# A graph layer on one core: edge bias seeded in PSUM, edge rows and indices laid out by the host

## The diff under test

The host pads and transposes the edge rows (`edge`, 128 x 1024 for every eight tiles), lays out `x`, `src` and `dst` by tile, and gives the first `dst` of each quad as `base`. The kernel no longer turns edge rows or indices. ScalarE writes the edge bias into one of four PSUM banks, TensorE adds the edge product onto it, and VectorE multiplies that bank by the gathered rows. The numbers 0 to 79, that the one-hot matrix is compared with, are copied once into PSUM and read there. The far check is done in three passes over one table, on VectorE in place of GpSimd.

```diff
@@ loads (sync engine; x was loaded by GpSimd, two chunks at a time)
+            def load_x(c):
+                t, n = chunk(c)
+                sp.dma_start(xt(t, n), x[:, t * D:(t + n) * D]).then_inc(x_loaded[c], 16)
...
+            sp.dma_start(dst_i[:], dst).then_inc(dst_loaded, 16)
+            sp.dma_start(base_all[:, 0:KQ], base.to_broadcast([P, KQ])).then_inc(base_loaded, 16)
...
-                sp.wait_ge(e_turned, 2 * g - 2)
-                sp.dma_start(e_sb[:, s, :].rearrange("p (c n) -> p c n", c=2),
-                             edge_attr[bass.ds(g * GE, GE), :].rearrange("(c p j) k -> p c (j k)", c=2, j=4)
+                sp.wait_ge(edge_mm, 4 * g - 4)
+                sp.dma_start(e_sb[:, s, :].rearrange("k (a e) -> k a e", a=1),
+                             edge[bass.ds(g, 1), :, :].rearrange("a k e -> k a e")).then_inc(e_loaded[s], 16)
@@ gpsimd
-            pool.wait_ge(dst_ready, 4)
-            pool.wait_ge(base_copied, 1)
...
-            pool.tensor_scalar(far[:], rel[:], 0.0, float(WIN - 1), ALU.max, ALU.min).then_inc(far_ready, 1)
...
+            pool.tensor_copy(dst_f[:], dst_i[:]).then_inc(idx_cast, 1)
+            pool.wait_ge(base_loaded, 16)
+            pool.tensor_copy(base_f[:], base_all[:]).then_inc(idx_cast, 1)
...
@@ scalar
-                nc.scalar.copy(eT_sb[:, u % 2, :, :], ps_T[u % 2][:]).then_inc(eT_ready, 1)
+            nc.scalar.copy(ps_I[:, 0:WIN], iota_w[:, 0:WIN]).then_inc(iota_shown, 1)
...
+            def seed(i, j):
+                m = 8 * i + j + 4
+                act.wait_ge(msg_ready, m - 3)
+                nc.scalar.copy(ps_E[j % 4][0:TE], bias2[0:TE, 1, :, :]).then_inc(seeded, 1)
@@ vector
-                                        iota_w[:, 0:WIN].unsqueeze(1).to_broadcast([P, 4, WIN]),
+                                        ps_I[:, 0:WIN].unsqueeze(1).to_broadcast([P, 4, WIN]),
...
-                nc.vector.tensor_tensor(msg[:, 2 * (u % 2) + r, :, :], ps_E[r][:], bias2[:, 1, :, :], ALU.add
-                                        ).then_inc(edge_added, 1)
...
-                dve.wait_ge(edge_added, m + 1)
-                nc.vector.tensor_tensor(msg[:, q, :, :], msg[:, q, :, :], gathered[:, s, 2 * q:2 * q + 2, :], ALU.mult
+                if not (isinstance(i, int) and i == 0 and u < 2):
+                    dve.wait_ge(seg_done, m - 3)
+                dve.wait_ge(edge_mm, m + 1)
+                nc.vector.tensor_tensor(msg[0:TE, q, :, :], ps_E[q][0:TE], gathered[0:TE, s, 2 * q:2 * q + 2, :], ALU.mult
                                         ).then_inc(msg_ready, 1)
@@ tensor
-                    last = nc.tensor.transpose(ps_T[u % 2][:, t, :], e_sb[:, s, j * K:(j + 1) * K], ident[:])
-                last.then_inc(e_turned, 1)
...
+                pe.wait_ge(seeded, m + 1)
                 for t in range(2):
-                    last = nc.tensor.matmul(ps_E[r][:, t, :], eT_sb[:, u % 2, 2 * r + t, :], we_sb[:],
-                                            start=True, stop=True)
+                    c = 2 * (j % 4) + t
+                    last = nc.tensor.matmul(ps_E[j % 4][0:TE, t, :], e_sb[:, (j // 4) % 2, c * TE:(c + 1) * TE], we_sb[:],
+                                            start=False, stop=True, skip_group_check=True)
...
+                for j in range(8):
+                    edge_product(i, j + 2)
+                    sum_pair(i, j)
@@ host
+    edge = edge.reshape(tiles // TPG, TPG * TE, k).transpose(0, 2, 1)
```

More of the change, by code:

```diff
@@ L23, with gnn_program @@
 import numpy as np
-def gnn_program(nc, x, src, dst, edge_attr, w_node, b_node, w_edge, b_edge, w_out, b_out, out):
+TE = 128
+TPG = 8
+QUAD = 4 * TE
+def gnn_program(nc, x, src, dst, base, edge, w_node, b_node, w_edge, b_edge, w_out, b_out, out):
     import concourse.bass as bass
@@ L36, in gnn_program @@
     P = 128
-    N, D = x.shape
-    E, K = edge_attr.shape
+    N, D = out.shape
+    G, K, GE = edge.shape
     H = D // P
     EPS = 1e-5
[L41 to L47, removed]
+    NTILE = src.shape[1]
+    KQ = base.shape[1]
     WIN = 80
-    IE = 2 * GE
+    IT = -(-KQ // 4)
+    PAIRS = 2 * KQ
     NT = -(-N // P)
@@ L55, in gnn_program @@
     NB = -(-N // BW)
[L56 to L58 removed]
+    AW = NB * BW
     NBLK = IT // 4
@@ L152, in gnn_program @@
         flag_ready = sem("flag_ready")
-        x_loaded = [sem(f"x_loaded{z}") for z in range(2)]
+        iota_shown = sem("iota_shown")
+        bank_open = sem("bank_open")
+        x_loaded = [sem(f"x_loaded{c}") for c in range(NQ)]
         stats_done = sem("stats_done")
@@ L225, in _ @@
         def _(sp):
+            def load_x(c):
+                t, n = chunk(c)
+                sp.dma_start(xt(t, n), x[:, t * D:(t + n) * D]).then_inc(x_loaded[c], 16)
+            load_x(0)
             sp.dma_start(wn_sb[:], w_node.rearrange("(h p) d -> p h d", p=P)).then_inc(wn_loaded, 16)
[L228 to L234, removed]
+            for t in range(2):
+                sp.dma_start(bias2[:, 0, t, :], b_node.rearrange("(a d) -> a d", a=1).to_broadcast([P, D])
+                             ).then_inc(bias_loaded, 16)
+            for c in range(1, 4):
+                load_x(c)
+            sp.dma_start(dst_i[:], dst).then_inc(dst_loaded, 16)
+            sp.dma_start(base_all[:, 0:KQ], base.to_broadcast([P, KQ])).then_inc(base_loaded, 16)
+            for c in range(4, 8):
+                load_x(c)
+            sp.dma_start(src_all[:], src).then_inc(idx_loaded, 16)
+            for c in range(8, NQ):
+                load_x(c)
+            for k, b in ((1, b_edge), (2, b_out)):
                 for t in range(2):
@@ L240, in _ @@
             for s in range(2):
-                sp.dma_start(e_sb[:, s, :].rearrange("p (c n) -> p c n", c=2),
[L242 to L247, removed]
-                sp.wait_ge(node_copied, v + 1)
[L249 to L254, removed]
+                sp.dma_start(e_sb[:, s, :], edge[s]).then_inc(e_loaded[s], 16)
+            for v in range(NPAIR):
+                sp.wait_ge(node_copied, v + 1)
+                sp.dma_start(rows_of(node_table, 2 * v, 2), msg[:, v % 2, :, :]).then_inc(node_stored[v % 2], 16)
             sp.wait_ge(node_copied, NPAIR + 1)
@@ L280, in _ @@
             with sp.If(flag > 0):
[L281 to L295, removed]
+                with sp.Fori(0, G) as g:
+                    with sp.Fori(0, TPG) as j:
+                        sp.wait_ge(g_go, g * TPG + j + 1)
+                        sp.dma_start(e_sb[:, 0, 0:TE].rearrange("k (a e) -> k a e", a=1),
+                                     edge[bass.ds(g, 1), :, bass.ds(j * TE, TE)].rearrange("a k e -> k a e")
+                                     ).then_inc(g_loaded, 16)
             sp.wait_ge(last_ready, 1)
@@ L327, in _ @@
                       ).then_inc(consts_set, 1)
[L330 to L338, removed]
@@ L378, in _ @@
             gather(IT - 1, 0)
-            gather(IT - 1, 1, TT)
+            gather(IT - 1, 1, 4)
             pool.wait_ge(flag_ready, 1)
@@ L390, in gather_tile, with deviation @@
                                             ).then_inc(g_rows, 16)
-                with pool.Fori(0, -(-E // P)) as tau:
-                    gather_tile(tau)
         @block.scalar
         def _(act):
-            def deviation(i, z):
-                act.wait_ge(moments_done, 2 * i + z + 1)
-                nc.scalar.activation(std[:, z, :], mv[:, z, :, 1], ACT.Sqrt, bias=eps_col[:, 0:1]).then_inc(std_done, 1)
-            def normalise(i, u):
-                v = 4 * i + u
-                z = u // 2
-                act.wait_ge(scale_ready, 2 * i + z + 1)
-                if not (isinstance(i, int) and i == FIRST):
-                    act.wait_ge(h_turned, v - 3)
-                for t in range(2):
-                    last = nc.scalar.activation(h_sb[:, z, 2 * (u % 2) + t, :], xt(2 * v + t), ACT.Relu,
-                                                bias=nmr[:, z, 2 * (u % 2) + t:2 * (u % 2) + t + 1],
-                                                scale=rstd[:, z, 2 * (u % 2) + t:2 * (u % 2) + t + 1])
+            def deviation(c):
+                act.wait_ge(moments_done, c + 1)
+                nc.scalar.activation(std[:, c % 2, :], mv[:, c % 2, :, 1], ACT.Sqrt, bias=eps_col[:, 0:1]
+                                     ).then_inc(std_done, 1)
@@ L413, in normalise, with copy_hT @@
+            def normalise(v):
+                z = (v // 2) % 2
+                act.wait_ge(scale_ready, v // 2 + 1)
+                if v >= 2:
+                    act.wait_ge(h_turned, v - 1)
+                for t in range(tiles_in(v)):
+                    col = 2 * (v % 2) + t
+                    last = nc.scalar.activation(h_sb[:, v % 2, t, :], xt(2 * v + t), ACT.Relu,
+                                                bias=nmr[:, z, col:col + 1], scale=rstd[:, z, col:col + 1])
                 last.then_inc(h_ready, 1)
-            def copy_hT(i, u):
-                v = 4 * i + u
+            def copy_hT(v):
@@ L417, in copy_hT @@
```

(245 more changed lines are left out.)

350 lines of the change are left out of this document (121 added, 229 removed).

## The computation

```python
h = jnp.maximum(_layernorm(x, axis=-1), 0.0)
node_t = h @ W_node + b_node
edge_t = edge_attr_128 @ W_edge + b_edge
messages = node_t[src] * edge_t
aggregated = jax.ops.segment_sum(messages, dst, num_segments=6250)
out = x + (aggregated @ W_out + b_out)
```

## The kernel as it stood

| | before |
|---|---|
| median of three runs | 2238.22 us |
| span of the profiled execution | 2244.4 us |
| GpSimd busy, 1646 instructions | 1674.8 us (75%) |
| TensorE busy | 1881.4 us (84%) |
| VectorE busy | 1468.7 us (65%) |
| ScalarE busy | 296.3 us (13%) |
| chain that ended last | POOL 33%, issue 26%, DMA 23%, DVE 7% |

### Profiler output for the unedited kernel

The page is one execution under the profiler, slowest core; times in us unless marked ns, Lnnn a source line. Parts: engine busy times, 40 slices in busy tenths (PEclk is TensorE's granted clock), DMA queues, the critical chain, the costliest instruction groups (busy, mean ns, idle before and its releaser), DMA issues.

```text
span 2244.4 us, 41460 instructions
## 1 busy us (share of the span) xinstructions
PE 1881.4 (84%) x11811; PEld 1556.8 (69%) x11811; DVE 1468.7 (65%) x2844; ACT 296.3 (13%) x523; POOL 1674.8 (75%) x1646
## 2 busy tenths in 40 slices
PE   5788888888888888888888888888888888888887
PEld 4676676766776776776776776766776776776776
DVE  5666666666666666666666666666666666666665
ACT  4411111111111111111111111111111111111110
POOL 4477777777777777777777777777777777777775
PEclk9899999999999999999999999999999999999998
DMA  7344544545445555555555555555555555555553
GB/s 221 107 147 146 153 150 150 154 152 152 151 155 151 151 156 150 152 154 151 151 156 152 151 155 151 150 154 152 152 154 152 152 155 151 151 153 154 152 153 97
DMA packets 149000, 339.51 MB, mean 151 GB/s; under 512 B 30158, under 2 KB 44068, under 8 KB 148782
## 3 DMA queue, kind: packets, MB, share of 16 engines
q0 software_dynamic: 79152, 217.79, 34.2%
q1 hardware_dynamic: 63574, 115.48, 15.5%
q10 hardware_dynamic: 6256, 6.03, 0.8%
HBM read 326.38 MB, written 12.80 MB: 151 GB/s over the span
## 4 chain that ended last, share of the span: by engine, by line
POOL 33%; issue 26%; DMA 23%; DVE 7%; DVEq 5%; PE 4%; POOLq 1%; ACT 0%; SPq 0%; ACTq 0%
POOL gathered L370 33%; DMA gathered<-node_table,src_stage 22%; DVE msg L636 4%; DVEq L651 4%; PE ps_E L809 1%; PE ps_E L878 1%; DMA aggT<-in_dst 1%; DVE src_stage L659 1%; PE ps_A L893 1%; DVE msg L646 1%; DVE aggT L654 1%; DVE src_stage L589 0%; DMA node_table<-msg 0%; DVEq L654 0%; DVEq L659 0%
## 5 line engine op out<-in xcount | busy, mean ns | idle before, releaser
L370 POOL DMA_INDIRECT gathered<-node_table,src_stage x1612 | 1633.1, 1013 | 507.1 <-issue 440.6
L893 PEld LDWEIGHTS ps_A<-sel,msg 128*128 128x128 f32 x6448 | 801.0, 194 | 567.8 <-DVE msg L646 544.8
L893 PE MATMUL ps_A<-sel,msg 128*128 128x80 f32 x6448 | 902.4, 284 | 307.3 <-DVE msg L646 307.1
L878 PE MATMUL ps_E<-we_sb,eT_sb 128*128 128x256 f32 x3224 | 861.4, 390 | 20.8 <-ACT eT_sb L471 20.7
L646 DVE TENSOR_TENSOR msg<-msg,gathered 128x512 f32<-128x512 f32 x806 | 558.9, 693 | 441.1 <-DMA gathered<-node_table,src_stage 433.5
L636 DVE TENSOR_TENSOR msg<-ps_E,bias 128x512 f32<-128x512 f32 x806 | 554.5, 688 | 172.1 <-PE ps_E L878 171.4
L878 PEld LDWEIGHTS ps_E<-we_sb,eT_sb 128*128 128x128 f32 x3224 | 559.8, 193 | 69.2 <-DVE msg L636 23.3
L471 ACT COPY eT_sb<-ps_T 128x512 f32<-128x512 f32 x403 | 235.6, 585 | 1721.2 <-PE ps_T L866 1721.2
L866 PE MATMUL ps_T<-ident,e_sb 128*128 128x128 f32 x1612 | 245.4, 275 | 0.0
L654 DVE TENSOR_TENSOR aggT<-aggT,ps_A 128x160 f32 x403 | 129.8, 322 | 113.0 <-issue 105.4
L625 DVE TENSOR_TENSOR sel<-iota_w,rel 128x320 f32<-128x320 f32 x403 | 195.2, 484 | 0.0
(11 more groups left out here) (67 smaller groups left out, 168.3 us busy)
## 6 DMA issues: line engine op xcount, KB each, us to landing
e_sb<-in_edge_attr SPq DMA_DIRECT2D x201, 512.0 KB
gathered<-node_table,src_stage POOLq DMA_INDIRECT x1612
x_sb<-in_x POOLq DMA_DIRECT2D x12, 512.0 KB, 5.3
node_table<-msg SPq DMA_DIRECT2D x24, 256.0 KB, 2.1
out<-out_sb ACTq DMA_DIRECT2D x23, 256.0 KB, 5.1
aggT<-in_src SPq DMA_DIRECT2D x1, 800.0 KB
aggT<-in_dst SPq DMA_DIRECT2D x1, 800.0 KB
wn_sb<-in_L_gnn_W_node SPq DMA_DIRECT2D x1, 256.0 KB, 2.8
```

Of the source, the lines that this page charges most:

```text
L370: pool.indirect_dma_start(out=gathered[:, s, j, :], out_offset=None, in_=node_table, in_offset=bass.IndirectOffsetOnAxis(ap=src_stage[:, s ...
L878: last = nc.tensor.matmul(ps_E[r][:, t, :], eT_sb[:, u % 2, 2 * r + t, :], we_sb[:], start=True, stop=True)
L893: last = nc.tensor.matmul(ps_A[u % 2][:, h, 0:WIN], msg[:, 2 * (u % 2) + r, t, h * P:(h + 1) * P], sel[:, u % 2, 2 * r + t, :], start=(r = ...
```

## Forecast, written ahead of the run

The prediction took GpSimd's issue of 1612 gathers to bound the edge stage. From 2238 us it took 98 us for shorter issues and 28 us for an earlier start, giving 2112 us, range 2085 to 2155.

## Timing with the edit

New time over old: 0.9534, so faster.

The changed kernel takes 2132.78 us, the median of four runs (2130.65 to 2136.74), beside 2238.25 us for the kernel before, run four times with it: a ratio of 0.9534, with a 95% interval of 0.9514 to 0.9554. The profiled execution's span went from 2244.4 to 2134.9 us, 109.5 us less.

What follows compares the result with a forecast made beforehand.

Steps and rivals of the forecast that it cites:

- the edge stage: Edge stage: bounded by GpSimd's issue of 1612 gathers, 1013 ns each with 0.30 us between, from 102.0 to 2224.8 us.
- the start: Node products before the first gather: gathers start near 74 us instead of 102.0 us, 28 us less.
- the work that leaves VectorE and TensorE is worth nothing by itself: Edge stage: removing VectorE's bias pass and TensorE's transposes gains nothing by itself, being off the path of the gathers' issue.
- The gain in the gathers: Edge stage: a PSUM operand for multiplication and comparison removes most gather delays, 106 us less about 8.
- The way to a slower kernel: Edge stage: TensorE loses its clock through waits; a tenth of 403 quads costs 150 us, 2262 us; slower has chance 0.03.

Runs made afterwards that it cites:

- run 557: Not a label: 557 counts gathers; "that run" is the changed kernel with VectorE's multiplication reading a constant SBUF tile instead of the PSUM bank, 2179.63 us.

## Looking back

### Why the prediction was right on the edge stage and wrong on the start

**The cause.** The kernel became faster because GpSimd issues its gathers faster: 1612 indirect DMAs went from a mean of 1013 ns to 950 ns, 101.9 of the 109.5 us between the two profiled spans. Before, a gather that started while VectorE multiplied or compared two SBUF tiles was held until near the end of that pass; with one operand in PSUM it is not (396 gathers started under the multiplication before and took 94.3 us more in all; 241 do now, for 0.4 us). When the multiplication read a constant SBUF tile in place of the PSUM bank (which leaves out the edge term), the kernel took 2179.6 us for 2132.8; with an additional 806 passes that read PSUM, which bring VectorE's busy share back to 65%, it took 2136.5 us. So it is the operands and not the load of VectorE. With the passes and operands of before all put back on VectorE, in nearly the old order, beside the new loads and TensorE work it took 2208.8 us: 76 of 105 us. The last 30 us go with how many gathers happen to start under such a pass (324 under the multiplication and 75 under the comparison there, 396 and 298 before); what places them was not isolated.

The Trainium skill says in "SBUF — State Buffer", section "Who interferes with whom", that a VectorE instruction with two SBUF inputs contends with a GpSimd instruction that reads SBUF, and one with at most one SBUF input outside the two-port modes does not. The trace agrees, for an indirect DMA whose list of rows lies in SBUF: before the change up to 1.46 us under a multiplication of two SBUF tiles, after it at most 0.96 us under one that reads a PSUM bank.

**That the work that leaves VectorE and TensorE is worth nothing by itself.** Right for VectorE: 806 passes of 0.68 us put back on PSUM cost about 4 us. For TensorE nothing was run that puts the transposes back, so this half is not shown.

**The gain in the gathers.** The prediction took the gathers' excess over their median, 106 us, less 8 us for passes left on SBUF, 98 us; it was 101.9 us, and the median of 947 ns was the right floor.

**The start, the term that was mis-sized.** The prediction had the first gather at 74 us, from 25 pairs of node tiles at 2.3 us and 15 us to start and store (which add up to 72.5 us). It started at 95.4 us, a gain of 6.6 us for 28; these 21 us are about the whole distance between 2112 and 2133 us, as the smaller differences in the sum, some 4 us each way, cancel.

Start and store took about 25 us for 15: the first pair reached VectorE only at 18.3 us, and from the last full pair's pass (88.96 us) to the first gather it took 6.4 us. The pairs between took 70.7 us for 57.5, for two reasons. The change moved the loads of `x` to the queue that also stores the results, and VectorE stood 12.1 us waiting for a store behind them; with the stores of `node_table` on GpSimd's queue the wait was 6.4 us and the first gather came at 89.7 us. And in the steady part two pairs took 5.42 us, 2.71 each, since ScalarE's copy of a turned pair stood behind a square root that waited for VectorE; with that square root one pair later in ScalarE's order the pace was 2.17 us, and the first gather came at 88.3 us. The two were not run together, and neither made the whole kernel faster than the changed one by more than the noise. An estimate from the pace and from the gap that goes away, the one at 50 to 60 us, does not see the gap that comes, at 23 to 35 us.

**The way to a slower kernel.** The prediction's rival was that TensorE, waiting for ScalarE to write the bias into the PSUM banks, falls to a lower clock and then sets the pace, at 2262 us. The granted clock did fall a little, to 0.94 to 0.95 from 400 to 2000 us for 0.98 to 1.00 before, still the upper of its two levels for most of that time. TensorE did not set the pace: it stood idle 384.6 us waiting for the multiplication, and the multiplication 949.2 us waiting for the gathers.

### What to carry to other kernels

Where GpSimd's issue of indirect DMAs sets the pace, compare the mean and the median of one issue: here the difference, times their number, was 106 us, of which 101.9 came back, and the timeline showed what ran when the long ones began. Passes of VectorE with one operand in PSUM cost this kernel next to nothing, and passes with two SBUF tiles cost it about 100 us though VectorE was busy only 65% of the time. When loads move to another queue, look what else that queue carries and how soon it is needed.

### What was not expected of the hardware

A delay hangs on the moment at which the gather starts. One that starts 0.07 us into a multiplication of two SBUF tiles (427.72 and 427.65 us, in the kernel with that operand put back) took 1.45 us and ended 0.83 us after the pass; where it starts first, it isn't delayed: with a gather at 1205.86 us and a multiplication at 1206.24 us in the same run it took 0.95 us. In that run 557 gathers started while VectorE was idle and had a multiplication begin inside them, and none took more than 0.96 us. So the cost of the same passes changed from 43 to 74 us when a harmless pass moved them in time. Nor did a gather hold a pass that began after it: in the same run, a multiplication that began inside a gather took 0.68 to 0.72 us, no longer than the others (0.68 to 0.77 us).
